# A graph network's edge attention: the edge weight's one-row product on 128 rows, 13 early values, exponential's table loaded by a dummy instruction

## What was changed

`We` and `ew` get 128 partitions. `We` is set to zero and its real row is loaded into partition 0; the edge weights are loaded into all 128 partitions. So the second product of a value runs over 128 rows, 127 of which are zero in `We`. `EARLY` for attention 0 goes from 10 to 13. A dummy Exp of one column is issued ahead of the early values, and a dummy Sigmoid behind the real exponential; 3 instead of 4 values are evicted ahead of the exponential. Two more memsets and one wait come at the start of the program.

```diff
--- before.py
+++ after.py
@@ -365,7 +365,9 @@
                 pool.memset(w.power[:], -0.5).then_inc(ones_made, 1)
                 pool.memset(w.eps[:], EPS).then_inc(ones_made, 1)
                 pool.memset(w.two[:], 2.0).then_inc(ones_made, 1)
-                pool.wait_ge(ones_made, 7)
+                pool.memset(w.We[:], 0.0).then_inc(ones_made, 1)
+                pool.memset(w.spare[:], 0.0).then_inc(ones_made, 1)
+                pool.wait_ge(ones_made, 9)
                 pool.affine_select(out=w.ident[:], in_=w.ident[:], compare_op=ALU.not_equal, fill=1.0, base=0,
                                    pattern=[[-1, 128]], channel_multiplier=1).then_inc(ones_made, 1)
 
@@ -422,7 +424,7 @@
                         dve.wait_ge(gate_step, g)
 
                     dve.wait_ge(loaded, LOADED)
-                    dve.wait_ge(ones_made, 8)
+                    dve.wait_ge(ones_made, 10)
                     for l in range(LAYERS):
                         next_gate(dve.tensor_tensor(gate_cols[:, l, 0:1], beta3[:, l, 0:1], beta3[:, l, 2:3], ALU.add))
                         next_gate(dve.tensor_tensor(gate_cols[:, l, 1:2], beta3[:, l, 1:2], beta3[:, l, 2:3], ALU.subtract))
@@ -518,7 +520,7 @@
             @block.tensor
             def _(pe):
                 pe.wait_ge(loaded, LOADED)
-                pe.wait_ge(ones_made, 8)
+                pe.wait_ge(ones_made, 10)
                 for l in range(LAYERS):
                     last = pe.transpose(small[:, l * D:(l + 1) * D], w.Wskip[:, l], w.ident[:])
                 last.then_inc(products_made, 1)
@@ -572,7 +574,8 @@
                     act.dma_start(w.We_col[:], a["L0_gnn_We"].rearrange("l o f -> f (l o)")).then_inc(later_loaded, 16)
                     act.dma_start(w.b1a[:], a["L1_gnn_b1a"].rearrange("(h f) -> f h", h=2)).then_inc(later_loaded, 16)
                     act.dma_start(w.b1b[:], a["L1_gnn_b1b"].rearrange("(f o) -> f o", o=1)).then_inc(later_loaded, 16)
-                act.dma_start(w.We[:], a["L0_gnn_We"].rearrange("l o f -> o l f")).then_inc(later_loaded, 16)
+                act.wait_ge(ones_made, 8)
+                act.dma_start(w.We[0:1], a["L0_gnn_We"].rearrange("l o f -> o l f")).then_inc(later_loaded, 16)
                 act.dma_start(w.b2b[:], a["L1_gnn_b2b"].rearrange("(o f) -> o f", o=1).to_broadcast([TILE, D])).then_inc(later_loaded, 16)
 
                 def make_xn(k):
@@ -1171,10 +1174,10 @@
 
 
     U, C = 4, ECHUNK
-    EARLY = C if l else 10
+    EARLY = C if l else 13
     with phase(nc, f"att{l}") as ph:
         hd, hs = edge.hd, edge.hs
-        ew = ph.sb("ew", [1, U, CH])
+        ew = ph.sb("ew", [128, U, CH])
         qs, prod = ph.sb("qs", [128, 2, CH]), ph.sb("prod", [128, 2, CH])
         sel = ph.sb("sel", [128, C, 128])
         ind = ph.sb("ind", [128, 32])
@@ -1234,7 +1237,7 @@
                 def load_weight(k):
                     q = k % U
                     hold(sp, ph.seen, m.v, made(k - U))
-                    sp.dma_start(ew[:, q], weight_row(a, k)).then_inc(ew_loaded[q], 16)
+                    sp.dma_start(ew[:, q], weight_row(a, k).to_broadcast([128, CH])).then_inc(ew_loaded[q], 16)
 
                 def load_cont(k):
                     q = k % U
@@ -1391,12 +1394,15 @@
                     steps(C, [(0, source), (1, query), (1, value)])
                 else:
                     steps(C, [(0, query)])
-                    for k in range(4):
+                act.activation(w.spare[:, 1:2], w.spare[:, 0:1], ACT.Exp)
+                if l == 0:
+                    for k in range(3):
                         value(k)
                 act.wait_ge(shifted, 1)
                 act.activation(ex[:], run[:], ACT.Exp).then_inc(exps_made, 1)
+                act.activation(w.spare[:, 2:3], w.spare[:, 0:1], ACT.Sigmoid)
                 if l == 0:
-                    for k in range(4, EARLY):
+                    for k in range(3, EARLY):
                         value(k)
                 steps(C, [(0, late_value), (1, gate)])
 
@@ -1808,7 +1814,7 @@
         L = LAYERS
         w = Group(
             W_in=sb("W_in", [128, D]), Wq=sb("Wq", [128, L, D]), Wk=sb("Wk", [128, L, D]), Wv=sb("Wv", [128, L, D]),
-            Wskip=sb("Wskip", [128, L, D]), We=sb("We", [1, L, D]), We_col=sb("We_col", [128, L]), gate_h=sb("gate_h", [128, L, D]),
+            Wskip=sb("Wskip", [128, L, D]), We=sb("We", [128, L, D]), spare=sb("spare", [128, 4]), We_col=sb("We_col", [128, L]), gate_h=sb("gate_h", [128, L, D]),
             gate_out=sb("gate_out", [128, L, D]), heads=sb("heads", [128, D + 32]), blocks=sb("blocks", [128, D]), ident=sb("ident", [128, 128]), minus=sb("minus", [128, 128]),
             W1a=sb("W1a", [128, 2, 256]), W1b=sb("W1b", [128, 2, D]), W2a=sb("W2a", [128, 2, 256]),
             W2b=sb("W2b", [128, 2, D]), b_in=sb("b_in", [128, 1]), bq=sb("bq", [128, L]), bk=sb("bk", [128, L]),
```

## What the kernel has to compute

```python
q = (h @ Wq + bq).reshape(n, HEADS, C)
k = (h @ Wk + bk).reshape(n, HEADS, C)
v = (h @ Wv + bv).reshape(n, HEADS, C)
e = (edge_attr @ We).reshape(-1, HEADS, C)      # edge_attr (E, 1), We (1, 128)
k_j = k[src] + e
alpha = jnp.einsum('ehc,ehc->eh', q[tgt], k_j) / jnp.sqrt(jnp.float32(C))
amax = jax.ops.segment_max(alpha, tgt, num_segments=n)
ex = jnp.exp(alpha - amax[tgt])
denom = jax.ops.segment_sum(ex, tgt, num_segments=n)
a = ex / denom[tgt]
msg = (v[src] + e) * a[..., None]
out = jax.ops.segment_sum(msg, tgt, num_segments=n).reshape(n, HID)
x_r = h @ Wskip + bskip
beta = jax.nn.sigmoid(jnp.concatenate([out, x_r, out - x_r], axis=-1) @ Wbeta)
return beta * x_r + (1.0 - beta) * out
```

## The kernel as it stood

| what | value |
|---|---|
| median of 3 runs | 2247.82 us |
| the runs | 2231.37, 2260.85, 2247.82 us |
| span of the profiled execution | 2234.0 us (its own device time was not recorded apart from the runs) |
| busy: TensorE, VectorE, ScalarE, GpSimd | 87%, 73%, 59%, 55% of the span |
| attention 0 in the trace | about 485 to 720 us |
| attention 1 in the trace | about 1094 to 1385 us |
| 650 to 680 us (loop of attention 0): TensorE, VectorE busy | 30.00 us, 27.88 us of 30 |
| one load of an edge-weight chunk into one partition | 2.0 KB |
| one load of an edge-weight chunk spread over 128 partitions (for the keys) | 250.0 KB |

### Its profile

One profiled execution on the slowest core, in us unless ns is written; L12 is line 12 of the kernel. 1 busy time (PEld: TensorE's weight loads), 2 busy tenths in 40 slices (PEclk: granted clock), 3 DMA queues, 4 the chain that ended last, 5 costly groups with the idle time before them and its releaser, 6 DMA issues. The chain is left out here.

```text
span 2234.0 us, 31317 instructions
## 1 busy us (share of the span) xinstructions
PE 1952.7 (87%) x7584; PEld 1108.7 (50%) x7584; DVE 1628.7 (73%) x3468; ACT 1311.3 (59%) x2509; POOL 1218.2 (55%) x944
## 2 busy tenths in 40 slices
PE   3799999989998698888588697599999999599997
PEld 2444444444333344444233243477777777355554
DVE  6899999957699799999333588577777775355553
ACT  3688888852222577777333211577778786466662
POOL 7566566428850333333588233555555555788874
PEclk9999999999799899999799799699999999799999
DMA  7888888744121899999544133999999996744531
GB/s 174 256 260 259 253 256 256 239 141 103 24 51 33 280 371 364 371 360 365 175 122 122 42 111 111 279 307 322 324 328 331 324 335 198 178 125 123 129 100 25
DMA packets 285898, 476.10 MB, mean 213 GB/s; under 512 B 82182, under 2 KB 158867, under 8 KB 285594
## 3 DMA queue, kind: packets, MB, share of 16 engines
q1 hardware_dynamic: 235494, 440.94, 61.9%
q0 software_dynamic: 46400, 33.03, 7.4%
q10 hardware_dynamic: 3824, 0.13, 0.1%
HBM read 272.01 MB, written 202.55 MB: 212 GB/s over the span
## 5 line engine op out<-in xcount | busy, mean ns | idle before, releaser
L390 POOL DMA_INDIRECT first_x<-in_x,first_index x200 | 262.4, 1312 | 157.6 <-ACT first_xn L584 77.1
L1003 POOL TENSOR_TENSOR last_xh<-last_xin,last_hin 125x512 f32<-125x512 f32 x100 | 127.0, 1271 | 210.6 <-DMA last_xin<-in_x 207.7
L785 POOL DMA_INDIRECT second_entry<-node_map,second_si x100 | 129.2, 1292 | 202.2 <-DVE src_row L800 178.3
L1087 PE MATMUL last_psH<-last_g,W2a 128*128 128x500 f32 x400 | 189.4, 597 | 14.7 <-DVE last_hid L1049 14.6
L1096 PE MATMUL last_psO<-W2b,last_hid 128*125 128x128 f32 x1600 | 191.1, 273 | 0.0
L1096 PEld LDWEIGHTS last_psO<-W2b,last_hid 128*125 128x125 f32 x1600 | 182.7, 188 | 0.9 <-issue 0.9
L203 ACT ACTIVATE last_xn<-last_x,last_nb,last_rstd 125x128 f32<-125x128 f32 x400 | 164.0, 487 | 0.2 <-DVE last_nb L1043 0.2
L1138 POOL DMA_INDIRECT out<-elast_o,elast_ends x100 | 125.6, 1256 | 52.9 <-issue 45.3
L544 PE MATMUL first_psW<-first_h,W_in 128*128 128x500 f32 x300 | 152.7, 591 | 0.0
L856 PE MATMUL second_psZ<-second_h,gate_h 128*128 128x500 f32 x200 | 106.0, 612 | 50.7 <-DVE second_y L811 28.5
L1130 POOL DMA_INDIRECT att_rows<-h_rows,src_row x100 | 129.5, 1295 | 30.6 <-issue 29.0
(11 more groups left out here) (289 smaller groups left out, 5107.4 us busy)
## 6 DMA issues: line engine op xcount, KB each, us to landing
hT<-first_h SPq DMA_DIRECT2D x100, 250.0 KB
yT<-first_y SPq DMA_DIRECT2D x100, 250.0 KB
second_yin<-yT SPq DMA_DIRECT2D x50, 500.0 KB
second_hin<-hT SPq DMA_DIRECT2D x50, 500.0 KB
yT<-second_y SPq DMA_DIRECT2D x50, 500.0 KB
last_yin<-yT SPq DMA_DIRECT2D x50, 500.0 KB
first_x<-in_x SPq DMA_DIRECT2D x100, 224.0 KB
h_rows<-second_rows SPq DMA_DIRECT2D x50, 448.0 KB
```

The costliest lines, as they stand in the source:

```text
L390: pool.indirect_dma_start(x[:, to % X, j], None, a["x"], bass.IndirectOffsetOnAxis(index[:, end, r % 2, j:j + 1], 0), bounds_check=last_no ...
L785: pool.indirect_dma_start(entry[:, q], None, scratch.node_map, bass.IndirectOffsetOnAxis(si[:, q], 0), bounds_check=last_node, oob_is_err= ...
L1003: pool.tensor_tensor(xh[:, q % 4], xin[:, q], hin[:, q], ALU.add).then_inc(m.xh, 1)
L1087: last = pe.matmul(psH[h][:, 0:CH], w.W2a[:, 0, h * 128:(h + 1) * 128], g[:, q % 2], start=True, stop=True)
```

## Expected

It took TensorE's slow early values to bound attention 0's loop start: 9.5 us sooner, about 1.7 from first products and 1 to 2 from three chunks, about 12 us off 2247.82, giving 2236 us, range 2218 to 2256.

## Measured

Faster: a run takes 0.69% less time than it did.

The changed kernel takes 2227.02 us (median of 6 runs, 2224.1 to 2232.3). The kernel before, run beside it on the same chip, takes 2248.25 us (6 runs, 2231.37 to 2260.85). The ratio is 0.9931, with a 95% interval from 0.9902 to 0.9961: faster by 0.7%, within 2%.

A forecast was written before the change was run, and what follows sets the result against it.

The forecast's parts named there:

- the early values ended last, not the softmax: Attention 0, ahead of the chunk loop: the softmax weight is there some 9.5 us before the loop's first product.
- zero rows would keep the clock: Early values of attention 0: 128 rows keep the clock near full, 1.68 us a value, 21.8 us for 13.
- the feared other side: Early values: clock stays low despite 128 rows, values end near 593 us, time about 2252 us; no separate chance given.
- The 2 us added for a stall of ScalarE and for the larger edge-weight loads: Early values: 2 us added for stopped eviction with two PSUM banks and 250 KB loads, ending at 578 us.
- The softmax weight was to come at 576.7 us at the latest: Ahead of attention 0's loop: the exponential loses a 1.28 us table load, so the weight does not bind.
- The loop's start was put at 1.7 us less: Start of attention 0's loop: its first four products, 3.70 us at the low clock, cost about 1.7 us less.
- The three chunks whose values were now made ahead of the loop: Attention 0's loop: three chunks without a value to make bring 1 to 2 us.
- Little gain from the cheaper product inside the loop: Attention 0's loop: VectorE is busy 27.88 of 30 us, so the cheaper product brings little.
- Attention 1 was put at nothing: Attention 1 waits for gathers and VectorE, its table load already lies off the path: no gain.
- The prediction's sum: Whole kernel: about 12 us less of 2247.82, near 0.5%, less than the runs' own spread.

## Review

### Why the prediction was right, and where it was off

The main cause is TensorE's clock while the early values of attention 0 are made, those that stand ahead of the loop over its chunks. Before the change each value was a product on 128 rows and one on a single row, TensorE was busy for all of the 30 us between 560 and 590 us, and the granted clock there was 0.52, that is mostly the lower of its two levels, 1.2 instead of 2.4 GHz. With the second product on 128 rows, 127 of them zeros, it was 1.00. With that part of the change alone the kernel took 0.9933 of its time before (0.9900 to 0.9966), the whole change 0.9931 (0.9902 to 0.9961); with the other parts alone, 13 early values and the moved table loads, 1.0017 (0.9983 to 1.0050); and with the edge weights loaded into all 128 partitions but multiplied on one row, the clock fell again, to 0.55 in that window. The padded product is also cheaper at full clock, 1.68 instead of 2.06 us a value, but that is the smaller part: an estimate from these figures is that ten values at 2.06 us would have taken 20.6 us, where they took 33.1 before the change. That one row instead of 128 makes the clock fall is shown; whether it is the few rows or the pauses that come with them is not.

Point by point:

- That the early values ended last, not the softmax, was right: 9.6 us lay between the softmax weight and the loop's first product before the change, and the loop started 9.4 us sooner after the first value.
- That zero rows would keep the clock was right, and was the step most in doubt. Against the feared other side, the clock low in spite of the 128 rows, all 13 values followed at 1.68 us but for one wait.
- The 2 us added for a stall of ScalarE and for the larger edge-weight loads came out near the mark, with one wrong part: the whole stall was 1.69 us and it was ScalarE's, which held back two PSUM banks until the exponential and a table load were done. For the loads, 250 KB instead of 2, nothing had to be added: TensorE had no other wait among the early values, and with wide loads and a one-row product the stage was no longer than before.
- The softmax weight was to come at 576.7 us at the latest, and came at 575.95 with the first value 2.3 us later than in the trace before; it did not bind. From the first value to the weight's end it took 19.2 us instead of 23.6, so this path lost 4.3 us and not only the 1.28 us of the table load: before the change the exponential's data were ready at 561.75, and it stood behind the eviction of the fourth value, at 564.05. With the 128 rows alone the weight came 20.7 us after the first value and did bind: there TensorE waited 3.67 us for it.
- The loop's start was put at 1.7 us less, and its first products took 1.84 instead of 3.70 us, 1.86 less; they are two products in four matmul records, and not four as the prediction has it. The three chunks whose values were now made ahead of the loop were put at 1 to 2 us less in it and gave 2.0 (4.91 us a chunk instead of 5.58). Little gain from the cheaper product inside the loop was forecast and none came: the late chunks followed at 5.58 us before and after, VectorE's pace.
- Attention 1 was put at nothing, and took 291.7 us before and 291.8 after, although TensorE was busy there for 236.2 us instead of 246.1.
- The prediction's sum, about 12 us, compares with 13.5 us in the stretch of the trace that the change touches. The medians differ by 21.2 us, and the ratio's interval allows 8.8 to 22.0 us (of 2248.25). The two profiled executions differ by 8.3 us only: beside the stretch, the dense second pass was 3.3 us shorter after the change and the dense last pass 6.2 us longer. Between two traces of the kernel before, these passes differ by 2.5 and 2.0 us, and the edge pass by 4.1; that kernel's median was 2242.90 us in 19 later runs, some 5 us less than beside the change. So what lies between 13.5 and 21.2 can be put down to no phase, and it is left open whether any of it is the change's. So is the longer last pass: from its first product to the edge pass's first it took 519.0 and 521.0 us in the two traces of the kernel before, and 523.4 to 530.9 in those of the four kernels with the change or a part of it.
- The predicted time of 2236 us is above the 2227.02 measured by what was left open and by the 1.5 us that the sum fell short. The range, 2218 to 2256 us, also held the unchanged time and the 2252 us of the feared other side, so that the time alone could not have told the mechanisms apart; the traces do.

On the gate itself, the Trainium skill, page "TensorE: Matmul & The Clock Gate", in Part 1, says that the clock is granted by how busy TensorE has lately been, and gives 1.2 GHz for an idle engine and 2.4 GHz for a busy one. The two levels agree with the traces (the products of a value 1.03 us apart, then 1.96). The idle side agrees too: with the 128 rows alone the clock was low right after TensorE had waited 3.67 us for the softmax weight. But "busy" can't be read from the profile's busy time, which stood at 30.00 of 30 us while the clock was low; in the kernels traced here the number of rows of the second product made the difference.

The Trainium skill, page "ScalarE: Activation LUTs", section "What ACT_TABLE_LOAD costs", puts a table switch at 1283 ns for the load and some 1380 ns more for a drain, 2.66 us in all; by that figure the load moved off the exponential's path would, as an estimate, have been worth 2.66 us. In the kernel before the load took 1.28 us and the exponential started 0.01 us behind it, the load itself 0.02 us behind the eviction of a value, so the measurement decides for 1.28 us.

### What to carry to other kernels

Where TensorE is busy all the time and still slow, read the granted clock of that stage: here products on one row between full ones held it at half. Padding them with zero rows gave the clock back, and the padded products took less time, not more, even at full clock (a value in 1.68 us instead of 2.06); the wider loads have to be there without a wait. Where every other product had one row the clock fell; inside the loop, with one product in six on one row, it stayed at 1.00 and the padding brought nothing. Then look at what ends next, here the softmax weight, before judging companion changes: 13 early values and a preloaded table were a loss of 4 us in their stretch without the clock and a gain of 2 us with it. Read such effects in the stretch that they touch; two traces of one kernel agreed there to 0.1 us while their other phases differed by up to 4.

### What the hardware showed that was not expected

At the same full clock a value with a one-row product took 2.06 us, with 128 rows 1.68. The weight loads show where the 0.38 us lie. First with one row (edge weights on 128 partitions, product on one), then with 128 in the changed kernel (weight-load records; the idle time before each in brackets):

```profile
555.27 0.29 PEld L1305 LDWEIGHTS att_bank<-att_ew,We 1*128 1x128 f32 x2 [0.74 <-issue]
...
556.30 0.30 PEld L1304 LDWEIGHTS att_bank<-hs,Wv 128*128 128x128 f32 x2 [0.74 <-issue]
```

```profile
557.13 0.19 PEld L1305 LDWEIGHTS att_bank<-att_ew,We 128*128 128x128 f32 x1 [0.23 <-issue]
...
557.97 0.19 PEld L1304 LDWEIGHTS att_bank<-hs,Wv 128*128 128x128 f32 x1 [0.23 <-issue]
```

Where the row count changes between 128 and 1 from one product to the next, the weight load comes 0.74 us behind the one before it and no longer ahead of the product that uses it; between products of 128 rows the pause is 0.23 us.

When the clock fell was not the same from kernel to kernel: in the four traces with one-row products the first slow product started 6.1, 6.1, 8.2 and 12.3 us after the first early value. What decides that was not tried.
